# Last-layer weights stored turned on the host, rounded on ScalarE and split on GpSimd, with a new order around them

## The diff under test

The host hands over `up` and `down` already turned, so the loads go straight to their place: `up[e]` into `uplo` (which moves out of the memory that the first attention shares, so that it can be loaded early) and `down[e]` into `dnT`. ACT rounds `uplo` into `uphi` (`high_weights`), POOL subtracts in place (`low_weights`). PE turns no weights any more, and its order, DVE's and ACT's in the second attention are written anew; part of that attention is begun under the last `moe_out`. `selGt` takes the place of `g3`, `mT0` is dropped for `mT` with two waits on ACT. POOL makes the bias rows before `round_queries(3)`. In the first expert stage the gate operations of sequence 1 are spread between the `gated` products. SP:

```diff
+            def up_weights(e):
+                sp.dma_start(uplo[:, 2 * F1 * e:2 * F1 * (e + 1)].bitcast(F32), A["up"][e]).then_inc(ld_up[e], 16)
             for g in range(NG):
                 sp.wait_ge(act_mT, g + 1)
-                sp.dma_start(qs[FD:P:R, 0, g, :], mT0[:, g, :]).then_inc(shifted[0][g], 16)
+                sp.dma_start(qs[FD:P:R, 0, g, :], mT[0:GH, g % 2, :]).then_inc(shifted[0][g], 16)
+            for e in range(0, 3):
+                up_weights(e)
             for b in range(1, NB):
                 sp.wait_ge(act_mT, NG + b)
                 for g in range(NG):
                     sp.dma_start(qs[FD:P:R, b, g, :], mT[GH * g:GH * g + GH, b % 2, :]).then_inc(shifted[b % 2][g], 16)
+                for e in range(3 * b, min(3 * b + 3, E1)):
+                    up_weights(e)
             sp.wait_ge(pe_fc, NB)
-            sp.wait_ge(dve_on, STEPS)
-            sp.wait_ge(act_onT, NB * NI)
-            sp.wait_ge(pool_mask, 1)
             for e in range(E1):
-                if e >= WR:
-                    sp.wait_ge(pe_upT, 3 * (e - WR + 1))
-                sp.dma_start(upn[:, e % WR, :, :], A["L1_ffn_gate_up_w"][e].rearrange("(c f) h -> f c h", f=P)).then_inc(ld_up[e], 16)
-                sp.dma_start(dnn[:, e % WR, :], A["L1_ffn_down_w"][e]).then_inc(ld_dn[e], 16)
+                sp.dma_start(dnT[:, e * F1:(e + 1) * F1], A["down"][e]).then_inc(ld_dn[e], 16)
```

POOL:

```diff
             spread_keys(3, 0, NG)
             ordered(g.iota(iota8[:, :, :], pattern=[[0, NT], [-1, E0]], base=E0, channel_multiplier=0,
                            allow_small_or_imprecise_dtypes=True))
-            for q in range(NG):
-                round_queries(3, q)
             for part in range(3):
                 ordered(g.memset(selGt[:, part, :], 1.0))
...
             g.tensor_tensor(onecol[:, :], onecol[:, :], identb[0:BR, 2 * GR + FC_ROW:2 * GR + FC_ROW + 1], ALU.add)\
                 .then_inc(pool_bias, 1)
+            for q in range(NG):
+                round_queries(3, q)
             g.wait_ge(ld_mask, 16 * NB)
             ordered(g.tensor_scalar(maskb[:, :, :], mask_i[:, :, :], 0.0, -BIG, ALU.is_equal, ALU.mult))
             g.memset(Vo[:, :, D:D + 1], 1.0).then_inc(pool_moe, 1)
...
+            def low_weights(e):
+                cols = slice(2 * F1 * e, 2 * F1 * (e + 1))
+                g.wait_ge(act_hi, e + 1)
+                g.tensor_tensor(uplo[:, cols], uplo[:, cols].bitcast(F32), uphi[:, cols].bitcast(F32), ALU.subtract)\
+                    .then_inc(pool_lo, 1)
             for b in range(2, NB):
                 layernorm_rstd(1, b)
-            for b in range(NB):
-                layernorm_rstd(2, b)
+            low_weights(0)
+            low_weights(1)
+            layernorm_rstd(2, 0)
+            low_weights(2)
+            low_weights(3)
+            layernorm_rstd(2, 1)
+            low_weights(4)
+            low_weights(5)
+            layernorm_rstd(2, 2)
+            layernorm_rstd(2, 3)
+            low_weights(6)
+            low_weights(7)
             for b in range(NB):
                 layernorm_rstd(3, b)
```

DVE:

```diff
-                v.tensor_copy(gT3[:, b, :], bank[7 if b else 5].bitcast(BF16)[0:BR, 0:SEQ]).then_inc(dve_gT, 1)
+                v.tensor_copy(gT3[:, b, :], bank[7 if b >= 2 else 5].bitcast(BF16)[0:BR, 0:SEQ]).then_inc(dve_gT, 1)
...
             fold(NG)
             normalise(STEPS - 1)
             gated(0, 0)
+            gate_scores(1, NI, 2 * NI)
+            first_best(NI, 2 * NI, r_s, 0, r_o1)
             gated(0, 1)
             attention_out(2)
+            second_best(NI, 2 * NI)
             gated(0, 2)
+            best_weights(NI, 2 * NI)
             gated(0, 3)
             layernorm_apply(1, 2)
-            gate_scores(1, NI, 2 * NI)
-            first_best(NI, 2 * NI, r_s, 0, r_o1)
+            gate_parts(NI, 2 * NI)
             attention_out(3)
-            second_best(NI, 2 * NI)
-            best_weights(NI, 2 * NI)
-            gate_parts(NI, 2 * NI)
+            copy_gates(1)
             layernorm_apply(1, 3)
-            copy_gates(1)
             for c in range(4):
                 gated(1, c)
...
             moe_out(0)
             for c in range(4):
                 gated(2, c)
+            layernorm_apply(2, 0)
             moe_out(1)
-            layernorm_apply(2, 0)
             copy_gates(3)
             for c in range(4):
                 gated(3, c)
+            layernorm_apply(2, 1)
             moe_out(2)
-            layernorm_apply(2, 1)
-            moe_out(3)
-            layernorm_apply(2, 2)
...
-            def low_weights(e):
-                for c in range(2):
-                    n = 2 * e + c
-                    cols = slice(n * SEQ, (n + 1) * SEQ)
-                    v.wait_ge(act_upT, 3 * e + c + 1)
-                    v.tensor_tensor(uplo[:, cols], bank[UPT[c]], uphi[:, cols].bitcast(F32), ALU.subtract).then_inc(dve_upT, 1)
...
-            low_weights(0)
-            layernorm_apply(2, NB - 1)
             softmax_shift(0)
-            low_weights(1)
-            for b in range(1, NB):
-                softmax_shift(b)
-            for b in range(NB):
-                if 1 <= b < NB - 1:
-                    layernorm_apply(3, b - 1)
-                if b < NB - 1:
-                    low_weights(2 * b + 2)
-                attention1_out(b)
-                if b < NB - 1:
-                    low_weights(2 * b + 3)
-            for b in range(NB - 2, NB):
-                layernorm_apply(3, b)
+            layernorm_apply(2, 2)
+            moe_out(3)
+            softmax_shift(1)
+            layernorm_apply(2, 3)
+            attention1_out(0)
+            softmax_shift(2)
+            layernorm_apply(3, 0)
+            attention1_out(1)
+            softmax_shift(3)
+            layernorm_apply(3, 1)
+            attention1_out(2)
+            layernorm_apply(3, 2)
+            attention1_out(3)
+            layernorm_apply(3, 3)
```

ACT:

```diff
-                s.activation(mT0[:, g, :], bank[7][0:GH, :], ACT.Copy, scale=-1.0).then_inc(act_mT, 1)
+                if g >= 2:
+                    s.wait_ge(shifted[0][g - 2], 16)
+                s.activation(mT[0:GH, g % 2, :], bank[7][0:GH, :], ACT.Copy, scale=-1.0).then_inc(act_mT, 1)
...
+                if b <= 2:
+                    s.wait_ge(shifted[0][NG - 1 if b == 1 else NG - 2], 16)
                 s.activation(mT[:, b % 2, :], bank[4][0:HEADS, :], ACT.Copy, scale=-1.0).then_inc(act_mT, 1)
...
+            def high_weights(e):
+                cols = slice(2 * F1 * e, 2 * F1 * (e + 1))
+                s.wait_ge(ld_up[e], 16)
+                s.activation(uphi[:, cols], uplo[:, cols].bitcast(F32), ACT.Copy).then_inc(act_hi, 1)
...
-            def copy_weights(e):
-                for c in range(3):
-                    s.wait_ge(pe_upT, 3 * e + c + 1)
-                    cols = slice((2 * e + c) * SEQ, (2 * e + c + 1) * SEQ)
-                    dst = uphi[:, cols] if c < 2 else dnT[:, e * F1:(e + 1) * F1]
-                    s.activation(dst, bank[UPT[c]], ACT.Copy).then_inc(act_upT, 1)
+                if b < NB - 1:
+                    high_weights(2 * b)
+                    high_weights(2 * b + 1)
...
-            copy_xT(2, 0, bank[XT2[0]])
-            copy_xT(2, 1, bank[XT2[1]])
...
+            copy_xT(2, 0, bank[0])
+            high_weights(6)
+            copy_xT(2, 1, bank[0])
+            high_weights(7)
+            softmax_exp(0)
             copy_probs(0)
-            for b in range(NB):
-                if b < NB - 1:
-                    copy_weights(2 * b + 2)
-                    copy_probs(b + 1)
-                if b >= 1:
-                    copy_xT(3, b - 1, bank[XT3[b - 1]])
-                if b < NB - 1:
-                    copy_weights(2 * b + 3)
-            copy_xT(3, NB - 1, bank[XT3[NB - 1]])
+            copy_xT(2, 2, bank[0])
+            softmax_exp(1)
+            copy_probs(1)
+            copy_xT(2, 3, bank[0])
+            softmax_exp(2)
+            copy_xT(3, 0, bank[XT3[0]])
+            copy_probs(2)
+            softmax_exp(3)
+            copy_xT(3, 1, bank[XT3[1]])
+            copy_probs(3)
+            copy_xT(3, 2, bank[XT3[2]])
+            copy_xT(3, 3, bank[XT3[3]])
```

PE, and the host:

```diff
-                elif b == 1:
+                elif b == 2:
                     pe.wait_ge(dve_x, NB)
                 else:
                     pe.wait_ge(dve_gT, b)
-                dst = bank[7 if b else 5].bitcast(BF16)
+                dst = bank[7 if b >= 2 else 5].bitcast(BF16)
...
             hidden(1, 0)
+            turn_gates(1)
             pe.wait_ge(dve_x, NB - 1)
             transpose_xn(1, EARLY, bank[0])
             hidden(1, 1)
-            turn_gates(1)
+            spread_gates(1, 0)
             hidden(1, 2)
+            spread_gates(1, 1)
             pe.wait_ge(xT_ready, NB + EARLY + 1)
             transpose_xn(1, NB - 1, bank[0])
-            spread_gates(1, 0)
-            spread_gates(1, 1)
             hidden(1, 3)
```

(83 more changed lines are left out.)

37 lines of the change are left out of this document (10 added, 27 removed).

## What the kernel has to compute

```python
x = x + _L0_xattn_ref(ctx, ctx, _layernorm(x), fm_w, fm_b, fc_w, fc_b)   # 16 heads, exp feature map
x = x + _L0_ffn_ref(_layernorm(x), ...)      # 8 experts of 64, top 2 of a sigmoid gate, plus a shared expert
x = x + _L1_xattn_ref(_layernorm(x), ctx, ctx, mask, Wq, bq, Wk, bk, Wv, bv, Wo, bo)   # one head, masked
x = x + _L1_ffn_ref(_layernorm(x), gate_w, gate_up_w, down_w)
# _L1_ffn_ref: 8 experts, top 2 of a softmax router
gu = jnp.einsum('th,efh->etf', x, gate_up_w)          # gate_up_w (8, 1024, 128)
gate, up = (gu[..., :F], gu[..., F:])
hact = up * jax.nn.gelu(gate, approximate=False)
expert_out = jnp.einsum('etf,ehf->eth', hact, down_w)  # down_w (8, 128, 512)
out = jnp.einsum('eth,te->th', expert_out, combine)
```

## Where the time went without the edit

| | us |
|---|---|
| median of 3 runs | 385.36 |
| the three runs | 384.67, 385.36, 389.5 |
| the profiled execution | 385.88 |
| its span, first to last instruction | 384.1 |
| PE busy | 304.9 (79%) |
| DVE busy | 219.4 (57%) |
| ACT busy | 161.3 (42%) |
| POOL busy | 149.6 (39%) |

### One profiled run, no edit

One profiled execution on the slowest core, in us unless ns is written; L12 is line 12 of the kernel. 1 busy time (PEld: TensorE's weight loads), 2 busy tenths in 40 slices (PEclk: granted clock), 3 DMA queues, 4 the chain that ended last, 5 costly groups with the idle time before them and its releaser, 6 DMA issues.

```text
span 384.1 us, 6281 instructions
## 1 busy us (share of the span) xinstructions
PE 304.9 (79%) x1964; PEld 218.9 (57%) x1965; DVE 219.4 (57%) x709; ACT 161.3 (42%) x255; POOL 149.6 (39%) x192
## 2 busy tenths in 40 slices
PE   6889798199988679889978541489999999999910
PEld 2344353164446447547867441268888888898810
DVE  5676265062557956463889958735455455455406
ACT  4478577047463423130565302023444444344404
POOL 4945308840102200111102314446776766665320
PEclk9999899689999969999999855579999999999975
DMA  7200000000000340000345110011111111122046
GB/s 245 73 4 1 5 1 4 2 0 5 0 3 0 108 139 1 2 1 0 106 145 190 42 40 0 13 37 36 48 50 41 48 48 45 44 48 41 22 127 223
DMA packets 16952, 19.09 MB, mean 50 GB/s; under 512 B 2336, under 2 KB 11904, under 8 KB 16928
## 3 DMA queue, kind: packets, MB, share of 16 engines
q1 hardware_dynamic: 14432, 13.67, 11.2%
q0 software_dynamic: 2496, 5.12, 5.1%
HBM read 13.99 MB, written 4.65 MB: 49 GB/s over the span
## 4 chain that ended last, share of the span: by engine, by line
PE 60%; DVE 22%; POOL 7%; issue 4%; DMA 4%; ACT 3%; SPq 0%; POOLq 0%; DVEq 0%; ACTq 0%
PE ps L1139 49%; PE ps L1631 4%; DVE xn L528 3%; DVE stats L516 2%; DVE uplo L762 2%; POOL rstd L365 2%; PE ps L1241 2%; DMA dnT<-y_dram 2%; PE ps L1144 1%; PE ps L1606 1%; DVE x L770 1%; DVE mv L519 1%; POOL qh L386 1%; DVE mx L573 1%; ACT ex L1013 1%
## 5 line engine op out<-in xcount | busy, mean ns | idle before, releaser
L364 POOL TENSOR_SCALAR rstd<-mv 128x4 f32<-128x4 f32 x16 | 4.0, 251 | 121.7 <-DVE mv L519 121.7
L481 POOL DMA_INDIRECT y_dram<-yb,dst_row x39 | 38.4, 984 | 33.0 <-DVE yb L903 33.0
L475 POOL DMA_INDIRECT xg<-xn_dram,src_row x39 | 37.9, 973 | 17.0 <-PE ps L1606 9.5
L1107 ACT ACTIVATE gl<-ps 128x512 f32<-128x512 f32 x39 | 23.3, 597 | 47.1 <-PE ps L1139 47.1
L1013 ACT ACTIVATE ex<-ps 77x1024 f32<-77x1024 f32 x32 | 30.9, 1015 | 27.5 <-PE ps L1139 27.5
L1139 PE MATMUL ps<-dnT,hhT 128*128 x312 | 41.4, 276 | 0.6 <-DVE yb L903 0.6
L573 DVE TENSOR_REDUCE mx<-ps 128x4 f32<-128x308 f32 x64 | 27.8, 474 | 24.0 <-PE ps L1139 23.2
L1139 PEld LDWEIGHTS ps<-dnT,hhT 128*128 128x128 f32 x312 | 37.8, 192 | 4.1 <-issue 0.8
L1113 ACT ACTIVATE hhT<-ps 128x512 f32<-128x512 f32 x39 | 23.3, 598 | 31.3 <-PE ps L1631 31.3
L1139 PE MATMUL ps<-uphi,xghi 128*128 x78 | 34.9, 448 | 0.9 <-DVE xghi L889 0.5
L889 DVE CAST xghi<-ps 128x128 fp32r<-128x128 f32 x39 | 11.4, 291 | 38.0 <-PE ps L1606 38.0
(11 more groups left out here) (222 smaller groups left out, 640.8 us busy)
## 6 DMA issues: line engine op xcount, KB each, us to landing
upn<-in_L_ffn_gate_up_w_dram SPq DMA_DIRECT2D x8, 512.0 KB, 3.9
dnn<-in_L_ffn_down_w_dram SPq DMA_DIRECT2D x8, 256.0 KB, 4.1
dnT<-y_dram SPq DMA_DIRECT2D x4, 512.0 KB, 6.4
xn_dram<-xn SPq DMA_DIRECT2D x4, 256.0 KB, 2.3
out_dram<-x SPq DMA_DIRECT2D x4, 256.0 KB, 2.3
x<-in_x_dram SPq DMA_DIRECT2D x3, 256.0 KB, 3.5
xg<-xn_dram,src_row POOLq DMA_INDIRECT x39, 2.6
y_dram<-yb,dst_row POOLq DMA_INDIRECT x39, 2.3
```

Of the source, the lines that this page charges most:

```text
L475: g.indirect_dma_start(xg[:, k % XR, :], None, xn_dram, bass.IndirectOffsetOnAxis(ap=src_row[:, k:k + 1], axis=0)).then_inc(gathered[k % X ...
L481: g.indirect_dma_start(y_dram, bass.IndirectOffsetOnAxis(ap=dst_row[:, k:k + 1], axis=0), yb[:, k % 2, :], None).then_inc(scattered[k % 2] ...
L1107: s.activation(gl[:, s_, :], bank[s_], ACT.Gelu).then_inc(act_gl, 1)
```

## Measured

The edit saved 3.7% of the run time.

The changed kernel took 372.91 us (median of 369.77, 371.18, 374.64 and 376.94) beside 385.58 for the kernel before, run next to it. The ratio is 0.963, 95% interval 0.951 to 0.974; it leaves out one disturbed run of the changed kernel, 376.94, and so sets the median of the other three, 371.18, beside 385.58. The forecast was 371.8, and 360 to 378.5. The four runs lie up to 7 us apart, so it is in part luck that their median falls within about 1 us of the forecast. The profiled execution took 371.18 us with a span of 369.2, where before had 385.88 and 384.1: 14.9 us less.

A forecast was written before the change was run, and what follows sets the result against it. Bounds: TensorE's stalls in the first attention and at the first experts' head, and DVE's program order in the second attention. -10.6 + 0.7 + 2.5 - 6.7 = -14.1; 385.9 - 14.1 = 371.8 us, range 360 to 378.5.

The forecast's parts named there:

- Bias rows: First attention's output projection: TensorE's stall goes and full clock returns, -10.6 us; VectorE tiles held beside POOL's chain, +0.7.
- the rival of a halved gain: First attention: TensorE's bias stall stays in part, half of the 10.6 us lost, 377 us; chance 0.08.
- Subtraction: POOL's `low_weights`, 128x1024 each: 2.14 us apiece from the mask addition's row, bounds 1.9 and 3.65.
- Head: Start of first expert stage: gates sooner, but held tiles and half clock delay `moe_out(0)`, +2.5 us; bounds -3.5 and +2.5.
- the holds: At `layernorm_apply(1, 3)` and `(2, 3)`: two VectorE tiles each wait out one POOL subtraction, 4.3 us per place.
- The first experts: Ahead of `moe_out(3)`: TensorE also does `scores1(0)` and one more turn, +0.9 us.
- Second attention: VectorE's chain of 37 us shortens; 30.3 us with the work ahead of `moe_out(3)` and held tiles, gain 6.7 us.
- its steps stay inside DVE's: Second attention: TensorE's steps stay within VectorE's despite a lower clock, 0.6 us to spare at `values1(1)` at half clock.
- Behind the last turn: After the second attention: the expert loop is left alone, no term in the sum.
- No hold: Rival at both held places: tiles go first, so POOL's subtractions hold nothing; 361.3 us, chance 0.18.
- The rule weighed: Softmax shift beside `rstd(2, 3)`: skill says any POOL instruction blocks DVE, 0.4 us more; a trace row was preferred.

The follow-up runs named there:

- head clear: Changed kernel with POOL waiting before `low_weights(0)` until `layernorm_apply(1, 3)` is through; 366.14 us, and 366.05 us when run again.
- attention clear: Changed kernel with `low_weights(6)` behind `(5)`, and `low_weights(7)` between the normalisations of sequences 2 and 3, after a wait for `layernorm_apply(2, 2)`; 370.54 us.
- head clear with the late apply: The head clear kernel with `layernorm_apply(2, 0)` put back behind `moe_out(1)`; 368.13 us.

## Looking back

### Why the prediction was right, point by point

*Bias rows:* -10.6 + 0.7 = -9.9 was the term, and -9.9 was measured by stretches (7.70 + 2.2), with the hold of `layernorm_apply(0, 3)` in it: its tiles took 2.43 us in place of 1.11, and TensorE saw 0.9 rather than 0.7. The kernel with this part alone gave 10.2. No other wait stood behind the stall in either; the rival of a halved gain is out.

*Subtraction:* priced at 2.14 by the nearest row, 2.34 to 2.37 measured, within the bounds. (The lower bound's 1.7 ns a column is the slope between `kb` products of 308 and 1232 columns, 0.70 and 2.26 us; the 2.58 named beside it is the mask addition's.) A pair of holds therefore cost 4.06 us of VectorE's time (5.17 for 1.11) instead of the 3.7 and 3.8 in the sum. The Trainium skill (GPSIMD Engine Reference, section 3.1, Elementwise), from which the prediction took an estimate of 2.25, was the nearer.

*Head:* the holds came where they were put, two tiles, each for the length of one subtraction; the term was +2.5 and is +1.6. The mis-sized step is the stretch at half clock. I took the 5.3 us after the idle time that the kernel before showed, and counted them from the end of the turn. In after it ends at about 134.7, 3.9 us after TensorE resumed at 130.81 and 3.1 after the next step began at 131.59; that is 1.1 us less than priced, and the dearer subtraction takes some of it back. Without the hold the prediction gave -3.5; head clear gives 63.40 against 69.28 less 2.2, so -3.7.

*The first experts* from `moe_out(0)` to `moe_out(3)`: only the 0.9 us of what TensorE now does ahead of `moe_out(3)` was counted. The stretch became 0.3 shorter instead, 1.2 better. With `layernorm_apply(2, 0)` ahead of `moe_out(1)`, `copy_gates(3)` follows `moe_out(1)` at once; that is 0.8 of the 1.2, as the experiment on it shows, and the working had left it out. The other 0.4 is as long as the wait of 0.43 us for `moe_out(2)`'s addition that the kernel before and the one with the bias rows alone show ahead of `moe_out(3)`, and under which the new work now lies; this was read from the traces, not tried.

*Second attention:* VectorE's chain was put at 29.4 us in place of 37, -7.6; the stretch of TensorE gives -6.76. VectorE's own chain, from its last `moe_out` addition to the end of its last tile, took 30.3 us. Two of its rows:

```profile
175.53 0.69 DVE L708 TENSOR_TENSOR x<-ps,x 128x512 f32<-128x512 f32 x1 [2.78 <-PE ps L1145]
...
200.47 0.18 DVE L769 RECIPROCAL srec<-ps 128x4 f32<-128x4 f32 x1 [0.51 <-PE ps L1145]
```

The hold was priced at 3.8 and is 4.0 (attention clear), the two waits for `rstd` at the end take 1.55 each rather than 1.45, and VectorE waits 0.51 us for TensorE's `values1(3)`, which the working left out. That step runs at half clock, 2.09 us for eight products that took 1.10 at full clock in `values1(0)`. So "its steps stay inside DVE's" failed at that one place; by the difference of 0.99 a full clock would have ended the wait, though no run here has one there. With the 0.9 in the stretch ahead, the term in the prediction's sum was -6.7; that it is near the -6.76 of this stretch alone is chance. Apart from this wait the mean clock of 0.68 did not set the end: at four of its steps TensorE waits for VectorE's tiles (the rows above show 1.03, 1.91 and 2.45 us; the fourth is 0.35).

*Behind the last turn* nothing was expected and 0.6 lost: TensorE waits 5.76 us for the first gathered rows, where before waited 4.92, from issues that stand at the same distance. All kernels of the new order show 31.4 to 31.7. Its cause was not tried.

*No hold* as a rival was put at 361.3; with the tiles cleared the kernel took 362.7. So its time was well priced, and its condition, that tiles slip in first, did not occur in any profile of the changed kernel.

*The rule weighed:* beside the 1.04 us power of `rstd` from 177.94 a VectorE reduction of one operand took 0.47 and the next operation, on two SBUF operands, 0.48, their usual time, so the short power doesn't hold them for its length, as the prediction took it from the row. Beside the subtraction the rule of the Trainium skill (SBUF — State Buffer, Who interferes with whom) agrees with the trace: the hold lasts for the whole instruction. The first tile at 126.09 ends when the first subtraction does, 2.34 us after that subtraction began.

The sum: -9.9 + 2.5 + 0.9 - 7.6 = -14.1 was predicted, and -9.9 + 1.6 - 0.3 - 6.8 + 0.6 - 0.2 is -15.0 measured, 14.9 by the spans. Each term is within 1.2 us, and the errors have both signs, so that the total is nearer than its parts; that much is luck. The mechanism was right: the bias rows' full gain, and held tiles at both places with TensorE waiting for them.

### What to carry to other kernels

When work goes to Pool, look at which VectorE instructions stand beside it, not only at whether Pool has time: a long SBUF-to-SBUF subtraction of Pool held VectorE's normalising tiles and its products of two SBUF operands one by one, each to its end. Products with one operand in PSUM were not held (0.69 us), nor was one reciprocal. Put the long instruction behind the tiles that somebody waits for, or beside VectorE work on PSUM; where neither can be had, cut it into short ones, which costs Pool 0.4 us in 2.3 here and made the kernel 4 to 6 us faster. A producer that is needed early and waits in a queue behind a consumer that is late (the bias rows behind the last queries) is the cheaper gain: it was two thirds of this change.

### What the runs showed that I had not expected

The lower clock level comes without a hold. Two profiles of one kernel (head clear) have the same waits ahead of `moe_out(0)`, 2.01 and 0.59 us in one, 2.00 and 0.59 in the other; one runs `moe_out(0)` at full clock, the other its first groups in 1.68 and 1.79 us for 1.11. Between `moe_out(0)` and `moe_out(3)` the stretch is 32.58, 34.13 or 35.68 us, steps of 1.55, in ten profiles of the new order (head clear with the late apply set aside). What decides between them no run here shows, and for that reason a difference of 3 us between two single executions of this kernel tells nothing by itself.

Also unexpected: the hold does not care for the size of what is held. A product of 128x4, usually 0.16 us long, took 2.01 beside a subtraction, and one of 128x32 took 2.22 for 0.18.
